# DLRM tower with layers on batches shifted by one side, hot products moved within the stage, and layer 3 on VectorE

### What does this kernel compute?

```python
e = jnp.stack([tbl_0[ids[:, 0]], ..., tbl_25[ids[:, 25]]], axis=1)       # (2048, 26, 128)
combined = jnp.concatenate([dense[:, None, :], e], axis=1)               # (2048, 27, 128)
interactions = jnp.einsum('bnd,bmd->bnm', combined, combined)
z = jnp.concatenate([dense, interactions[:, TRIU_I, TRIU_J]], axis=1)    # 128 + 351
h = jnp.concatenate([z, dense], axis=1)                                  # 607
h = jnp.maximum(h @ W_top1 + b_top1, 0.0)                                # 512
h = jnp.maximum(h @ W_top2 + b_top2, 0.0)                                # 256
y = h @ W_top3                                                           # 1
```

### Which lines change?

The 256 samples that the layers work on are shifted by one side: batch b holds side 1 of stage b - 1 and side 0 of stage b. Batch 0 has only its second half (the other half is set to zero), and a batch 8 of 128 samples (the last side) follows the last stage. In a stage the hot products come first, alternating with the transposes of side 0; then the products of side 0, the transposes of side 1 and layer 1 of batch i, and the products of side 1. Layer 2 of batch i runs in stage i + 1, with the hidden units as the stationary operand, so that samples lie on the partitions. Bias, ReLU and layer 3 of the second hidden layer move to VectorE (`results`), with the biases and weights repeated over the partitions. The dense features are given transposed (128 x 2048), loaded into `dense_in` and `denseT`, and copied by ScalarE, instead of being transposed on TensorE; the slots of the cold groups are therefore 17 and no longer 18, in five groups as before. VectorE's order becomes: triangle of the last side, one-hot pieces 3 to 8 of this stage, pieces 0 to 2 of the next one, triangle of side 0, results.

```diff
     Q = 4
-    GROUPS = [range(q, min(q + Q, NC)) for q in range(0, NC, Q)]
...
-    VISITS = [("cold", 0, 0), ("hot", 0, 0), ("cold", 0, 1), ("hot", 0, 1), ("cold", 0, 2), ("hot", 0, 2),
-              ("cold", 0, 3), ("cold", 0, 4), ("cold", 1, 0), ("hot", 0, 3), ("cold", 1, 1), ("hot", 0, 4),
+    VISITS = [("hot", 0, 0), ("cold", 0, 0), ("hot", 0, 1), ("cold", 0, 1), ("hot", 0, 2), ("cold", 0, 2),
+              ("hot", 0, 3), ("cold", 0, 3), ("cold", 0, 4), ("hot", 0, 4), ("cold", 1, 0), ("cold", 1, 1),
               ("cold", 1, 2), ("cold", 1, 3), ("cold", 1, 4)]
     assert len(VISITS) == SIDES * NG + NL
...
         def hidden1_at(m):
             return bankH[m // 2][:, (m % 2) * SB:(m % 2 + 1) * SB]
-        def hidden2_at(m):
-            return bankH[0][:, m * SB:(m + 1) * SB]
+        def last_hidden1_at(m):
+            return bankT[m % 2][:, m // 2 * P:(m // 2 + 1) * P]
+        def hidden2_at(side):
+            return bankH[0][:, side * H2:(side + 1) * H2]
...
-            def load_dense(i, side):
-                if i:
-                    k, count = cold_filled(i - 1, side, 0)
-                    sp.wait_ge(bankT_full[k], count)
-                sp.dma_start(rows[side][:, 0, :], dense_t[i * SIDES + side, :, :]).then_inc(dense_loaded[side], 16)
+            def load_dense(i):
+                wait(sp, dense_placed, i)
+                sp.dma_start(dense_in[:, :], dense[:, i * SB:(i + 1) * SB]).then_inc(dense_loaded, 16)
+            def load_denseT(b):
+                wait(sp, hid1_full, b * 2)
+                c0, c1 = (P if b == 0 else 0), (P if b == STEPS else SB)
+                sp.dma_start(denseT[:, c0:c1], dense[:, b * SB - P + c0:b * SB - P + c1]).then_inc(denseT_loaded, 16)
...
+            def store(b):
+                sp.wait_ge(y_ready, b + 1)
+                sp.dma_start(out[b, :, :], y_col[:, SIDES * b:SIDES * b + SIDES]).then_inc(y_stored[b % 2], 16)
...
-                                    bass.IndirectOffsetOnAxis(ap=idx[:, i * SIDES + side, slot - 1:slot], axis=0),
-                                ).then_inc(rows_loaded[side][q], 16)
+                            nc.gpsimd.indirect_dma_start(
+                                rows[side][:, slot, :], None, cold[slot][:, :],
+                                bass.IndirectOffsetOnAxis(ap=idx[:, i * SIDES + side, slot:slot + 1], axis=0),
+                            ).then_inc(rows_loaded[side][q], 16)
...
@@ -346,96 +352,107 @@
                 pe.wait_ge(pairs_ready, i * SIDES + (side + 1))
                 if side == 1:
-                    wait(pe, y_taken, i)
+                    pe.wait_ge(hid1_ready, i * 2 + 1)
+                else:
+                    wait(pe, pairsT_ready, i * SIDES)
                 for c in range(C):
-                    last = nc.tensor.transpose(bankH[side][:, c * P:(c + 1) * P], pairs[side][:, c * P:(c + 1) * P],
+                    last = nc.tensor.transpose(bankH[1][:, c * P:(c + 1) * P], pairs[side][:, c * P:(c + 1) * P],
                                                ident[:, :])
                 last.then_inc(pairsT_full, 1)
-            def layer1(i, m):
-                if m == 0:
-                    pe.wait_ge(pairsT_ready, i * SIDES + SIDES)
-                    pe.wait_ge(denseT_ready, i + 1)
+            def layer1(b, m, terms):
                 o, w = hidden1_at(m), slice(m * P, (m + 1) * P)
-                nc.tensor.matmul(o, wd[:, w], denseT[:, :], start=True, stop=False)
-                for c in range(C):
-                    last = nc.tensor.matmul(o, wp[:, c, w], pairsT[:, c, :], start=False, stop=c == C - 1)
-                if m % 2:
+                for c in terms:
+                    weights, x = (wd[:, w], denseT[:, :]) if c == 0 else (wp[:, c - 1, w], pairsT[:, c - 1, :])
+                    last = nc.tensor.matmul(o, weights, x, start=c == 0, stop=c == C)
+                if C in terms and m % 2:
                     last.then_inc(hid1_full, 1)
-            def layer2(i, m):
-                w = slice(m * P, (m + 1) * P)
+            def first_units(b, first):
+                pe.wait_ge(denseT_loaded, b * 16 + 16)
+                pe.wait_ge(pairsT_ready, b * SIDES + 1)
+                layer1(b, 2, range(C + 1))
+                layer1(b, 3, range(C + 1))
+                if not first:
+                    pe.wait_ge(y_ready, b)
+                layer1(b, 0, range(C + 1))
+            def layer2(b, side):
+                if side == 0:
+                    pe.wait_ge(hid1_ready, b * 2 + 2)
                 for c in range(M1):
-                    if m == 0 and c % 2 == 0:
-                        pe.wait_ge(hid1_ready, i * 2 + (c // 2 + 1))
-                    last = nc.tensor.matmul(hidden2_at(m), w2s[:, c, w], hid1[:, c, :],
+                    last = nc.tensor.matmul(hidden2_at(side), hid1[:, c, side * P:(side + 1) * P], w2s[:, c, :],
                                             start=c == 0, stop=c == M1 - 1)
-                if m == M2 - 1:
+                if side == 1:
                     last.then_inc(hid2_full, 1)
-            def layer3(i):
-                pe.wait_ge(hid2_ready, i + 1)
-                for c in range(M2):
-                    last = nc.tensor.matmul(bankH[1][0:1, 0:SB], w3s[:, c:c + 1], hid2[:, c, :],
-                                            start=c == 0, stop=c == M2 - 1)
-                last.then_inc(y_full, 1)
+            def last_layer1(b):
+                pe.wait_ge(denseT_loaded, b * 16 + 16)
+                pe.wait_ge(pairsT_ready, b * SIDES)
+                for m in range(M1):
+                    if m > 1:
+                        pe.wait_ge(last_hid1_ready, m - 1)
+                    o, w = last_hidden1_at(m), slice(m * P, (m + 1) * P)
+                    nc.tensor.matmul(o, wd[:, w], denseT[:, 0:P], start=True, stop=False)
+                    for c in range(C):
+                        last = nc.tensor.matmul(o, wp[:, c, w], pairsT[:, c, 0:P], start=False, stop=c == C - 1)
+                    last.then_inc(last_hid1_full, 1)
+            def last_layer2():
+                for c in range(M1):
+                    pe.wait_ge(last_hid1_ready, c + 1)
+                    last = nc.tensor.matmul(bankT[2][:, 0:H2], hid1[:, c, 0:P], w2s[:, c, :],
+                                            start=c == 0, stop=c == M1 - 1)
+                last.then_inc(hid2_full, 1)
             def step(i, first=False):
-                b = i - 1
+                hot_lot(i, 0)
                 transpose_group(i, 0, 0)
-                hot_lot(i, 0)
+                hot_lot(i, 1)
                 transpose_group(i, 0, 1)
-                hot_lot(i, 1)
+                hot_lot(i, 2)
                 transpose_group(i, 0, 2)
-                if not first:
-                    transpose_pairs(b, 0)
-                    transpose_pairs(b, 1)
-                hot_lot(i, 2)
+                hot_lot(i, 3)
                 transpose_group(i, 0, 3)
                 if not first:
-                    layer1(b, 0)
-                    layer1(b, 1)
+                    transpose_pairs(i - 1, 1)
                 transpose_group(i, 0, 4)
+                hot_lot(i, 4)
+                if not first:
+                    layer2(i - 1, 0)
+                products(i, 0)
                 transpose_group(i, 1, 0)
-                hot_lot(i, 3)
+                if not first:
+                    layer2(i - 1, 1)
                 transpose_group(i, 1, 1)
-                if not first:
-                    layer1(b, 2)
-                    layer1(b, 3)
-                hot_lot(i, 4)
+                transpose_pairs(i, 0)
                 transpose_group(i, 1, 2)
                 if first:
-                    products(i, 0)
-                    transpose_group(i, 1, 3)
-                    transpose_group(i, 1, 4)
-                    products(i, 1)
-                    return
+                    pe.wait_ge(small_loaded, SMALL * 16)
+                    pe.wait_ge(wd_ready, 1)
+                first_units(i, first)
                 transpose_group(i, 1, 3)
-                layer2(b, 0)
+                layer1(i, 1, range(0, C // 2 + 1))
                 transpose_group(i, 1, 4)
-                products(i, 0)
-                layer2(b, 1)
+                layer1(i, 1, range(C // 2 + 1, C + 1))
                 products(i, 1)
-                layer3(b)
             for side in range(SIDES):
                 pe.wait_ge(slack_ready, side + 1)
             pe.wait_ge(ident_ready, 1)
             step(0, first=True)
-            pe.wait_ge(small_loaded, SMALL * 16)
-            pe.wait_ge(wd_ready, 1)
-            step(1)
-            with pe.Fori(2, STEPS) as i:
+            with pe.Fori(1, STEPS) as i:
                 step(i)
-            last = STEPS - 1
-            transpose_pairs(last, 0)
-            transpose_pairs(last, 1)
-            for m in range(M1):
-                layer1(last, m)
-            for m in range(M2):
-                layer2(last, m)
```

(182 more changed lines are left out.)

37 lines of the change are left out of this document (9 added, 28 removed).

### What did one profiled run look like?

The page is one execution under the profiler, slowest core; times in us unless marked ns, Lnnn a source line. Parts: engine busy times, 40 slices in busy tenths (PEclk is TensorE's granted clock), DMA queues, the critical chain, the costliest instruction groups (busy, mean ns, idle before and its releaser), DMA issues.

```text
span 379.7 us, 13389 instructions
## 1 busy us (share of the span) xinstructions
PE 337.3 (89%) x6064; PEld 306.5 (81%) x6064; DVE 212.4 (56%) x229; ACT 164.3 (43%) x258; POOL 262.5 (69%) x280
## 2 busy tenths in 40 slices
PE   0476767999789997999999999999999999999986
PEld 0476756999569995799879997899879997999964
DVE  0889952974129741494438653693449751880110
ACT  2465432564215642255415634455425632464522
POOL 6787777777777777777777777777777777774000
PEclk9998989999969999899999999999999999999999
DMA  7999712431133321333114321333124311111000
GB/s 188 257 254 283 231 53 82 117 104 57 54 88 109 102 57 54 92 104 104 55 49 122 87 90 55 99 96 98 55 72 121 98 55 54 55 49 41 1 2 0
DMA packets 19348, 35.55 MB, mean 94 GB/s; under 512 B 6029, under 2 KB 9237, under 8 KB 19322
## 3 DMA queue, kind: packets, MB, share of 16 engines
q0 software_dynamic: 8704, 17.84, 17.1%
q1 hardware_dynamic: 10618, 17.34, 15.9%
HBM read 35.15 MB, written 0.01 MB: 93 GB/s over the span
## 4 chain that ended last, share of the span: by engine, by line
PE 83%; POOL 7%; issue 6%; DMA 2%; ACT 1%; DVE 0%; DVEq 0%
PE bankT L315 35%; PE gram L341 14%; PE bankH L362 11%; PE bankT L328 8%; PE bankH L371 7%; POOL rows L292 7%; PE bankH L360 4%; PE bankH L379 2%; DMA rows<-in_tbl,idx 2%; PE bankH L351 1%; DMA idx<-in_cold_ids 1%; ACT featT L453 0%; ACT featT L462 0%; DVE arena L588 0%; ACT arena L482 0%
## 5 line engine op out<-in xcount | busy, mean ns | idle before, releaser
L292 POOL DMA_INDIRECT rows<-in_tbl,idx x272 | 261.7, 962 | 84.3 <-issue 82.6
L582 DVE TENSOR_TENSOR onehot<-ids_wide,row_no 125x2048 fp32r<-125x2048 int32 (+1 forms) x72 | 170.2, 2403 | 54.0 <-PE bankT L315 53.2
L315 PE MATMUL bankT<-onehot,table_high 125*128 125x256 f32 x608 | 155.1, 294 | 3.6 <-issue 3.6
L315 PE MATMUL bankT<-onehot,table_low 125*128 125x256 f32 x608 | 150.5, 287 | 0.0
L315 PEld LDWEIGHTS bankT<-onehot,table_high 125*128 125x128 f32 x608 | 119.0, 196 | 4.6 <-issue 4.0
L315 PEld LDWEIGHTS bankT<-onehot,table_low 125*128 125x128 f32 x608 | 119.1, 196 | 0.2
L453 ACT COPY featT<-bankT 128x512 f32<-128x512 f32 (+1 forms) x80 | 87.1, 1163 | 19.5 <-PE bankT L328 17.7
L462 ACT COPY featT<-bankT 128x256 f32<-128x256 f32 (+1 forms) x80 | 43.6, 662 | 81.5 <-PE bankT L315 80.8
L341 PE MATMUL gram<-featT 128*32 128x26 f32 x4096 | 54.2, 196 | 16.2 <-issue 10.2
L341 PEld LDWEIGHTS gram<-featT 128*32 128x32 f32 x4096 | 45.9, 111 | 26.9 <-issue 25.1
L588 DVE STREAM_TRANSPOSE arena<-gram 128x832 f32<-128x832 f32 x16 | 16.8, 1050 | 84.5 <-PE gram L341 80.0
(11 more groups left out here) (20 smaller groups left out, 76.4 us busy)
## 6 DMA issues: line engine op xcount, KB each, us to landing
ids_wide<-in_hot_ids SPq DMA_DIRECT2D x32, 256.0 KB, 3.5
rows<-in_tbl,idx POOLq DMA_INDIRECT x272
arena<-in_tbl SPq DMA_DIRECT2D x7, 448.0 KB
arena<-in_tbl SPq DMA_DIRECT2D x2, 560.0 KB
rows<-in_dense SPq DMA_DIRECT2D x16, 64.0 KB
ids_wide<-in_hot_ids SPq DMA_DIRECT2D x8, 128.0 KB, 3.2
wp<-in_w_pairs SPq DMA_DIRECT2D x1, 768.0 KB, 12.8
w2s<-in_w SPq DMA_DIRECT2D x1, 512.0 KB, 12.8
```

The source lines that it names most:

```text
L292: nc.gpsimd.indirect_dma_start(rows[side][:, slot, :], None, cold[slot - 1][:, :], bass.IndirectOffsetOnAxis(ap=idx[:, i * SIDES + side, s ...
L315: last = nc.tensor.matmul(o, table[h][x][0:R, c, :], onehot[n % RING][0:R, at:at + SB], start=not begun, stop=c == CH[h] - 1 and x == 1, s ...
L582: nc.vector.tensor_tensor(made, given, row_no_of(h0, chunks).broadcast_to(shape), ALU.is_equal)\
```

### What were the times without the change?

| | before |
|---|---|
| measured time, median of 3 (lowest to highest) | 382.36 us (379.04 to 383.12) |
| profiled execution: its own time, its span | 381.48 us, 379.7 us |
| TensorE matmul busy | 337.3 us (89%) |
| GpSimd busy | 262.5 us (69%) |
| VectorE busy | 212.4 us (56%) |
| ScalarE busy | 164.3 us (43%) |
| chain that ended last | TensorE 83%, GpSimd 7%, issue 6%, DMA 2% |
| HBM read | 35.15 MB, 93 GB/s over the span |

### What was expected?

TensorE bounds the stages, with GpSimd's gathers becoming the floor. Products end at 58 + 2 x 45.4 + 5 x 40.8 = 353 us (352 by gathers); with an 11.5 us tail, span 364.5, time 366.5; predicted 367 us, range 361 to 374.

### Faster or slower?

The kernel now needs 3.7% more time.

The changed kernel took 394.39 us (median of 4 runs, 392.98 to 396.82), the kernel before 380.7 us beside it (4 runs): a ratio of 1.0369, 95% interval 1.0267 to 1.0472. It is slower, where 367 us was forecast. The profiled execution took 395.25 us, its span is 393.4 us.

What follows compares the result with a forecast made beforehand.

Steps and rivals of the forecast that it cites:

- Stage 0 would end near 58 us: First stage: hot products, first side's products and part of layer 1 fit TensorE's waits for gathered rows; 58 instead of 62.5 us.
- Stages 1 and 2 would take 2 x 45.4 us: The two early stages after stage 0: still some 4 us longer each by their clock, 45.4 us each.
- A clean stage, one without such gaps, would fall from 42.0 to 40.8 us: Each later stage: TensorE loses layer 3 and two dense transposes, so a stage falls from 42.0 to about 40.8 us.
- Layer 3: In each stage: layer 3 leaves TensorE, removing 0.81 us and a small gap.
- the two dense transposes: In each stage: two transposes of dense features leave TensorE, removing about 0.2 us.
- Gathers would be the floor: All stages: GpSimd's gathers become the floor, last one at about 346 us, 42.5 us per stage; products end at 352 us.
- The tail would be 11.5 us: Behind the last products: layers 1 and 2 halve on 128 samples, layer 3 leaves TensorE; about 11.5 us instead of 18.1.
- The strongest way to slower: Hot products: TensorE waits 4 us per stage for VectorE's one-hot pieces, about 390 us; slower by over 1% had chance 0.03.

### Why was the prediction wrong?

**The main cause.** The change loses 13.3 of its 13.7 us of span before stage 3, and 12.0 us of that in stage 0 (75.1 us instead of 63.1). Stage 0 now has to hold layer 1 of a ninth, half-empty batch, and not in idle time but in line: from the end of the first products (those of side 0) to the start of the second (side 1) it takes 10.9 us instead of 3.0, with 7.2 us of layer 1 in it. The second products take 2.5 us longer, because they run into two gaps (2.15 and 1.69 us) where the kernel before had one (1.52 us), and the first products end 1.6 us later. The prediction had the products of the first side and part of layer 1 fit into TensorE's idle time, and stage 0 end near 58 us.

The gaps are the second thing. While TensorE passes through its code for the first time, the products run into gaps of 11.2 us in all for which nothing but the issue of instructions is named; around the two pairs of gaps that come close together, the granted clock falls to half (1.2 GHz). Their number and place hang on where the instructions lie. With 12 of the 16 products of layer 1 left out of stage 0 the kernel took 381.2 us (1.0048 of the kernel before). With 12 tiny products in their place, the same number of instructions with next to no work, it took 391.1 us. Of the 9.9 us between these two, 2.8 us come before TensorE reaches the tiny products, and about 7 us hang on where the instructions lie. So of the 13 us that leaving the products out gave back about half is placement; the rest is the work, its chain and the start. With the whole change and 208 instructions more at the idle start it took 387.1 us.

That these are loads of instructions is read from the queues and from the places of the gaps. During the second products of stage 1 of the changed kernel two packets come on the instruction queue, and from 124 us on, when the loop of stages 1 to 7 repeats its code, one more in all. The first three lines below are of 115.9 to 124.4 us, the last is of the whole run:

```profile
q0 software_dynamic: 210, 0.46, 18.2%
q1 hardware_dynamic: 144, 0.13, 5.3%
q8 instruction: 2, 0.03, 2.0%
...
q8 instruction: 12, 0.20, 0.2%
```

The Trainium skill, "Runtime: NRT & Kernel Launch", section "Instruction fetch mechanics", says that an engine's instructions are refilled in blocks of 16 KiB (256 instructions) while it runs, and that crossing into a new block is mostly hidden. The size agrees with the trace (12 packets, 0.20 MB). The cost does not: it is not hidden in the products, where 256 matmuls of 26 columns and as many loads of weights pass in 2.3 us in stage 7, behind the last gather.

The places agree too. Counted over TensorE's matmuls and loads of weights from the start, the six gaps of the changed kernel stand behind numbers 705, 1217, 1473, 2241, 2753 and 3009, which differ by multiples of 256, and each ends 1.3 to 1.5 us after a packet on that queue has landed. With 208 instructions more, and with 48 fewer (256 less than that), the gaps lie multiples of 256 apart again, but the second products of stages 0 and 1 hold one gap each and not two: 5.2 and 5.3 us in all. The six kernels whose code lies as with the change all have six gaps, 9.3 to 11.2 us.

Left open: why a packet comes as late as it does, and so how long a gap gets (0.9 to 2.8 us in the changed kernel and its edits; 1.1 and 2.1 us at the same place of two of them), and how much of the 13.7 us is placement, since the kernel before has 10.2 us of such gaps itself, over three first passes, and was not shifted. Even the best place found is 2.3% slower (1.7 to 2.9%) than it.

**Point by point.**

- *Stage 0 would end near 58 us because TensorE idles there.* This is the step that failed most: it ended at 75.1 us, 17 of the 29 us of the error. The idle time was real (59 extra products fitted into it), but it lies before and between the hot products, and what the prediction put into it depends on them. The view showed one wait, for gathered rows; with that removed the next one stood just behind it. VectorE ended its one-hot pieces of stage 0 at 45.7 us (43.7 us before), and the last hot lot ran from 43.0 to 50.1 us. Making the last table half earlier started that lot 1.7 us sooner. Then products, triangle, transposes, copy and layer 1 follow one another until the second products at 67.4 us.
- *Stages 1 and 2 would take 2 x 45.4 us.* They took 94.0 us in sum. The prediction put the 4 us by which each was longer than a clean stage down to the clock. In the kernel before, the gaps of the products alone take 4.1 us in stage 1 and 2.8 us in stage 2, and gaps like these moved when the code of the changed kernel was shifted.
- *A clean stage, one without such gaps, would fall from 42.0 to 40.8 us.* It rose to 42.7 us. Layer 3 was sized well (0.74 us from start to start of the instructions); the two dense transposes brought next to nothing. What was missed is a new wait of 0.9 us ahead of layer 1 in every stage: ScalarE makes a cold copy of 1.17 us before the copy of the pairs that layer 1 needs. With the two copies exchanged the stage took 41.9 us and the kernel 389.2 us, 5 us less. The rest is another idle time of 0.3 us behind the second products and 0.4 us more for layer 1 (7.08 us instead of 6.72, from start to start); hot products and products took what they took before. Stages 3 to 7: 6.3 us of the error.
- *Gathers would be the floor: the last one at about 346 us, the products at an end 6 us later.* The last gather was sized well, it was issued at 348.2 us, but TensorE was then in the first half of stage 7 and ended its products at 379.4 us. (Over eight stages 346 us are 43 us each, not the 42.5 us of the prediction.) The exchange of copies shortened the stages without touching them.
- *The tail would be 11.5 us.* It was 14.0 us. Layer 1 did fall to half (3.6 us), but one side of the layer 2 of batch 7 stands in the tail too (1.73 us), and VectorE's results come behind TensorE in place of layer 3. Not foreseen was the store: the results are now a column over 128 partitions, and from the last of them to the end it takes 3.5 us (144 packets), where the row of the kernel before took 1.6 us (2 packets).
- *The strongest way to slower was VectorE's one-hot pieces, with 4 us of waits per stage and about 390 us.* The kernel did get slower, but not in this way. From stage 1 on VectorE makes all nine in one stretch, ahead of TensorE (below, for stage 4), which waits for pieces only in stage 0 (18.4 us, 15.0 of them before its first product):

```profile
213.93 21.01 DVE L582 TENSOR_TENSOR onehot<-ids_wide,row_no 125x2048 fp32r<-125x2048 int32 x9
```

### What carries over to other kernels?

Idle time can only be filled by work whose inputs are there: before work is moved into a gap, follow what it waits for, and look for the second wait behind the one that the profile names. When an order of work changes, walk the helper engine's queue as well: a copy that nobody waited for now stood ahead of one that TensorE needed, and exchanging the two was worth 5 us. And where a program runs dense, short instructions for the first time, compare it at more than one place of its code (some harmless instructions ahead of it) before a difference of 2% is put down to the work.

### What did the runs show of the hardware?

Adding 52 products of 26 columns at an idle start made the kernel 5 to 7 us faster (387.1 us instead of 394.4), and adding 12 of them in stage 0 of another kernel made it 9.9 us slower, about 7 of them behind the added products. The gaps of the products went from 11.2 to 5.2 us and from 5.3 to 10.9 us with it. Gaps of 0.9 us or more come on the first pass through the code alone, at some of the places that lie 256 of TensorE's instructions apart, and in all eleven traces they end 1.2 to 1.6 us after a packet of 16 KB on the instruction queue has landed.

In the seven kernels whose second products of stage 1 had two gaps of 1.5 us or more, with 1.6 to 2.2 us of products between, the granted clock fell to 0.5, and the next 32 hot products took 5.3 to 6.5 us; after gaps of 1.35 and 0.37 us it was 1.00, and they took 4.09 us. The length alone does not decide: after a single gap of 1.83 us in the second products of stage 0 they took 4.10 us, after one of 1.33 us, in another kernel, 5.31 us.
